# Eight-core MoE + attention + MoE block: five tables that set the instruction order of TensorE, ScalarE and VectorE are replaced

## What was changed

The five tables have new numbers; the functions, their waits, tiles and amounts of work are the same. In the new order TensorE changes between an "up" and a "down" 52 times rather than 100 times. At the start it issues fifteen ups and one down before the down of step 1 (before: twelve ups and one down). Runs of several downs (5 to 8, 17 to 22, 42 to 46, and 54 to 67 at the end) and of several ups (38 to 43, 57 to 60) take the place of much of the one-to-one alternation. ScalarE rounds up four of the five pieces of the weights (`high:1` to `high:4`) later, with squares less delayed before them; VectorE does the weighting of step 1 ahead of `split:1`, `low:1` and `low:2`. The attention of sequence 0 begins at an earlier step on all three engines, and on VectorE the routing of unit 2 comes further ahead of the attention norm of sequence 1.

```diff
 DOWNS_BEFORE = (
-    0, 0, 0, 0, 0, 0, 0, 1, 1, 1, 1, 1, 2, 3, 4, 5, 6, 7, 8, 11, 12, 13, 14, 15, 16, 17, 18, 19, 20,
-    22, 23, 24, 27, 30, 34, 34, 34, 35, 35, 35, 35, 35, 35, 35, 39, 42, 43, 44, 45, 46, 47, 48, 49,
-    50, 51, 52, 53, 54, 55, 56, 57, 58, 59, 60, 61, 62, 63, 64,
+    0, 0, 0, 0, 0, 0, 0, 0, 0, 1, 1, 1, 1, 1, 1, 9, 9, 10, 10, 13, 14, 15, 16, 17, 17, 25, 25, 27,
+    27, 27, 27, 28, 30, 31, 33, 33, 34, 34, 35, 35, 35, 35, 35, 35, 35, 35, 36, 47, 47, 47, 47, 48,
+    48, 49, 50, 51, 51, 51, 51, 51, 51, 52, 52, 53, 53, 53, 54, 54,
 )
 SQUARES_BEFORE = (
-    0, 1, 1, 2, 3, 4, 5, 7, 7, 7, 7, 7, 7, 8, 10, 11, 12, 13, 14, 17, 19, 21, 22, 23, 24, 25, 26,
-    27, 28, 29, 30, 31, 32, 33, 34, 35, 36, 37, 38, 39, 40, 41, 42, 43, 44, 45, 46, 47, 48, 49, 50,
-    51, 52, 53, 54, 55, 56, 57, 58, 59, 60, 61, 62, 63, 64, 65, 66, 67,
+    0, 1, 1, 2, 3, 4, 5, 6, 7, 8, 9, 10, 10, 11, 12, 15, 15, 16, 17, 18, 20, 21, 22, 23, 24, 25, 26,
+    27, 28, 28, 29, 31, 32, 33, 34, 35, 36, 37, 38, 39, 40, 41, 42, 43, 44, 45, 46, 47, 48, 49, 50,
+    51, 51, 52, 53, 55, 55, 56, 57, 58, 59, 60, 61, 62, 63, 64, 65, 66,
 )
 PE_SIDE = {
-    0: "xT:0 router:0", 1: "shared:0", 8: "xT:1", 10: "router:1", 11: "ccT:0", 28: "tables:0", 29: "ccT:1",
-    50: "hT:0", 52: "kv:0 q:0", 56: "shift:0 state:0.0", 57: "state:0.1 sums:0", 58: "outp:0", 61: "atT:0",
-    62: "y:0", 67: "xT:2", 68: "router:2", 75: "hT:1", 77: "q:1 kv:1", 78: "ccT:2", 79: "shift:1", 80: "state:1.0",
-    81: "state:1.1", 82: "sums:1 outp:1", 85: "atT:1", 86: "y:1", 92: "xT:3", 94: "router:3", 105: "ccT:3",
+    0: "xT:0 router:0", 1: "shared:0", 11: "xT:1", 13: "ccT:0", 20: "router:1", 31: "tables:0", 38: "ccT:1",
+    48: "hT:0", 49: "kv:0", 50: "q:0", 52: "state:0.0 state:0.1 shift:0", 54: "outp:0 sums:0", 57: "atT:0",
+    59: "y:0", 66: "xT:2", 67: "router:2", 79: "hT:1", 80: "q:1 kv:1 ccT:2", 81: "shift:1",
+    83: "state:1.0 state:1.1 sums:1", 85: "outp:1", 88: "atT:1", 89: "y:1", 94: "xT:3", 96: "router:3",
+    108: "ccT:3",
 }
 ACT_SIDE = {
-    0: "xT:0 sig:0", 1: "shared:0", 3: "high:0", 5: "high:1", 13: "xT:1", 15: "high:2", 16: "root:0", 17: "high:3",
-    18: "high:4", 19: "sig:1", 26: "sines:0", 33: "tables:0", 34: "root:1", 58: "hT:0", 60: "v:0 keys:0",
-    62: "sq:0", 64: "sums:0", 66: "atT:0", 68: "xT:2 sig:2", 78: "hT:1", 83: "v:1", 84: "root:2 sq:1", 85: "keys:1",
-    88: "sums:1", 90: "atT:1", 95: "xT:3", 97: "sig:3", 108: "root:3",
+    0: "xT:0 sig:0", 1: "shared:0", 3: "high:0", 22: "root:0", 28: "xT:1", 29: "high:1",
+    30: "sig:1 high:2 high:3 sines:0", 31: "high:4", 36: "tables:0", 44: "root:1", 50: "hT:0 v:0 keys:0",
+    53: "sq:0", 54: "sums:0", 57: "atT:0", 68: "xT:2 sig:2", 83: "hT:1", 87: "v:1 root:2", 88: "sq:1", 89: "keys:1",
+    94: "sums:1 atT:1 xT:3", 96: "sig:3", 112: "root:3",
 }
 DVE_SIDE = {
-    0: "norm:0 scale:0.0 scale:0.1 split:0 norm:1 route:0.0",
-    1: "route:0.1 scale:1.0 route:0.2 scale:1.1 route:0.3 low:0 route:0.4 split:1 route:0.5 low:1 low:2",
-    3: "low:3", 4: "low:4", 5: "route:1.0", 6: "route:1.1", 7: "route:1.2", 8: "route:1.3", 9: "route:1.4",
-    10: "route:1.5", 24: "xo:0", 25: "anorm:0.0", 26: "anorm:0.1", 27: "anorm:0.2", 29: "k:0", 30: "q:0 kf:0",
-    32: "qf:0.0 qf:0.1 state:0.0 state:0.1 at:0", 33: "x2:0 norm:2 scale:2.0 scale:2.1",
-    34: "split:2 xo:1 anorm:1.0 route:2.0 anorm:1.1 route:2.1 anorm:1.2 route:2.2 route:2.3 route:2.4 route:2.5 q:1 k:1",
-    36: "kf:1", 37: "qf:1.0", 38: "state:1.0", 39: "qf:1.1", 40: "state:1.1", 44: "at:1",
-    45: "x2:1 norm:3 scale:3.0 scale:3.1", 47: "split:3", 48: "route:3.0", 49: "route:3.1", 50: "route:3.2",
+    0: "norm:0 scale:0.0 scale:0.1 split:0 norm:1 route:0.0 low:0 route:0.1",
+    1: "route:0.2 scale:1.0 route:0.3 scale:1.1 route:0.4 route:0.5", 7: "split:1", 8: "low:1",
+    9: "route:1.0 low:2", 10: "low:3", 11: "route:1.1", 12: "route:1.2", 13: "route:1.3", 14: "route:1.4",
+    15: "low:4", 16: "route:1.5", 20: "xo:0", 21: "anorm:0.0", 22: "anorm:0.1", 23: "anorm:0.2", 25: "k:0 kf:0 q:0",
+    26: "state:0.0", 27: "state:0.1 qf:0.0 qf:0.1 at:0", 29: "x2:0", 30: "norm:2", 31: "scale:2.0", 32: "scale:2.1",
+    34: "split:2 route:2.0 route:2.1 xo:1 route:2.2 anorm:1.0 route:2.3 anorm:1.1 route:2.4 anorm:1.2 route:2.5 q:1 k:1",
+    36: "kf:1", 37: "qf:1.0", 38: "qf:1.1", 39: "state:1.0", 40: "state:1.1", 46: "at:1",
+    47: "x2:1 norm:3 scale:3.0 scale:3.1 split:3", 48: "route:3.0", 49: "route:3.1", 50: "route:3.2",
     51: "route:3.3 route:3.4 route:3.5 xo:2", 68: "xo:3",
 }
```

## What the kernel has to compute

```python
x = x + 0.5 * ffn(layernorm(x))      # router, top 8 of 64 experts, relu^2 experts, shared expert
x = x + attn(layernorm(x))           # 16 heads of 8, rope, Taylor softmax (1 + s + s*s/2)
x = x + 0.5 * ffn(layernorm(x))

def ffn(x):                          # x: 4096 tokens of 128
    # group-limited top-8 routing on sigmoid scores -> combine (tokens x 64)
    for wu, wd, c in zip(up_w, down_w, combine.T):   # 64 experts, inner width 64
        acc = acc + c[:, None] * (relu2(x @ wu) @ wd)
    return acc + relu2(x @ shared_up_w) @ shared_down_w
```

## Where the time went without the edit

| what | value |
|---|---|
| median of 3 executions | 151.25 us (151.23 to 151.34) |
| profiled execution: time, span of the slowest core | 151.1 us, 149.3 us |
| spans of the 8 cores | 148.2 to 149.3 us |
| TensorE matmul busy | 144.4 us (97%) |
| VectorE busy, ScalarE busy | 101.9 us (68%), 97.0 us (65%) |
| share of TensorE in the chain that ended last | 85% |
| granted TensorE clock, mean by core | 0.997 to 1.000 |
| relu (line 374), square (line 379), mean of one | 601 ns, 633 ns |
| weighting (line 393), mean of one | 689 ns |

### Its profile

One profiled execution on the slowest core, in us unless ns is written; L12 is line 12 of the kernel. 1 busy time (PEld: TensorE's weight loads), 2 busy tenths in 40 slices (PEclk: granted clock), 3 DMA queues, 4 the chain that ended last, 5 costly groups with the idle time before them and its releaser, 6 DMA issues.

```text
span 149.3 us, 3066 instructions; the slowest of 8 cores (148.2 to 149.3 us)
## 1 busy us (share of the span) xinstructions
PE 144.4 (97%) x1134; PEld 139.5 (93%) x1134; DVE 101.9 (68%) x361; ACT 97.0 (65%) x181; POOL 8.4 (6%) x32
## 2 busy tenths in 40 slices
PE   7899999999999999999999899999999999999993
PEld 7788969999999999999999799999999999999992
DVE  0868799999666769732487899993878954443541
ACT  3259999999987766400436999103386788777750
POOL 1372000070000000000000000000000000000000
PEclk9999999999999999999999999999999999999999
DMA  4999960000000000000000000000000000000001
GB/s 108 210 275 305 341 247 7 0 0 4 0 0 0 7 0 0 0 0 4 0 0 4 0 0 2 0 4 0 0 0 4 0 30 12 0 0 2 4 0 35
DMA packets 2463, 6.00 MB, mean 40 GB/s; under 512 B 400, under 2 KB 1296, under 8 KB 2448
## 3 DMA queue, kind: packets, MB, share of 16 engines
q1 hardware_dynamic: 2016, 5.52, 12.4%
q10 hardware_dynamic: 432, 0.29, 0.7%
HBM read 5.54 MB, written 0.26 MB: 39 GB/s over the span
## 4 chain that ended last, share of the span: by engine, by line
PE 85%; ACT 7%; DVE 5%; issue 1%; POOL 0%; DVEq 0%; POOLq 0%
PE banks L408 39%; PE banks L365 7%; PE banks L367 7%; PE banks L366 7%; PE banks L361 5%; PE banks L754 4%; PE banks L719 4%; PE banks L972 3%; ACT r L374 2%; PE banks L699 2%; ACT r L379 2%; ACT up_hi L337 1%; PE banks L620 1%; PE banks L471 1%; DVE best_in L507 1%
## 5 line engine op out<-in xcount | busy, mean ns | idle before, releaser
L408 PE MATMUL banks<-down_raw,r 128*128 128x128 f32 x544 | 71.4, 276 | 0.2 <-DVE r L393 0.2
L408 PEld LDWEIGHTS banks<-down_raw,r 128*128 128x128 f32 x544 | 66.4, 191 | 1.6 <-DVE r L393 0.6
L374 ACT ACTIVATE r<-banks 128x512 f32<-128x512 f32 x68 | 40.8, 601 | 28.4 <-PE banks L367 26.7
L393 DVE TENSOR_TENSOR r<-r,root 128x512 f32<-128x512 f32 x64 | 43.1, 689 | 21.5 <-ACT r L379 21.2
L379 ACT ACTIVATE r<-r 128x512 f32<-128x512 f32 x68 | 42.6, 633 | 1.4
L365 PE MATMUL banks<-xT_hi,up_hi 128*128 128x256 f32 x102 | 32.5, 318 | 0.0
L367 PE MATMUL banks<-xT_hi,up_lo 128*128 128x256 f32 x102 | 28.5, 280 | 0.0
L366 PE MATMUL banks<-xT_lo,up_hi 128*128 128x256 f32 x102 | 28.5, 280 | 0.0
L365 PEld LDWEIGHTS banks<-xT_hi,up_hi 128*128 128x128 f32 x102 | 19.4, 190 | 0.0
L366 PEld LDWEIGHTS banks<-xT_lo,up_hi 128*128 128x128 f32 x102 | 19.4, 190 | 0.0
L367 PEld LDWEIGHTS banks<-xT_hi,up_lo 128*128 128x128 f32 x102 | 19.2, 188 | 0.0
(11 more groups left out here) (136 smaller groups left out, 124.6 us busy)
## 6 DMA issues: line engine op xcount, KB each, us to landing
up_raw<-up_w SPq DMA_DIRECT2D x2, 640.0 KB, 10.4
down_raw<-down_w SPq DMA_DIRECT2D x2, 640.0 KB, 13.5
attn_b<-attn_in SPq DMA_DIRECT2D x1, 649.0 KB, 14.9
up_raw<-up_w SPq DMA_DIRECT2D x1, 512.0 KB, 8.1
down_raw<-down_w SPq DMA_DIRECT2D x1, 512.0 KB, 11.8
up_raw<-up_w SPq DMA_DIRECT2D x1, 256.0 KB, 6.8
down_raw<-down_w SPq DMA_DIRECT2D x1, 256.0 KB, 11.5
out<-x SPq DMA_DIRECT2D x2, 128.0 KB, 2.0
```

The lines of the kernel that those rows point to most:

```text
L374: nc.scalar.activation(r[:, n % NR], H[n % NH], ACT.Relu).then_inc(S["relu"], 1)
L393: nc.vector.tensor_tensor(r[:, n % NR], r[:, n % NR], weights, ALU.mult).then_inc(S["weighted"], 1)
L408: i = nc.tensor.matmul(ACC[:, s], r[:, n % NR, k, s * P:(s + 1) * P], down_raw[:, c], start=c == 0 and s == 0, stop=c == NC - 1 and s == B ...
```

## Expected

TensorE was taken to bound the kernel, busy for 144.4 of the 149.3 us span. The terms -0.5 - 0.5 + 0.3 = -0.7 us led from 151.25 to 150.5 us, range 149.8 to 151.6 us.

## Measured

Run time went down by 0.64%.

| | before | after |
|---|---|---|
| median of 4 executions | 151.3 us (151.23 to 151.35) | 150.33 us (150.27 to 150.36) |
| ratio after to before | | 0.9936, 95% interval 0.9918 to 0.9953 |
| span of the profiled execution, slowest core | 149.3 us (core 0) | 148.5 us (core 1) |
| mean span of the 8 cores, profiled execution | 148.9 us | 147.3 us |
| TensorE in the chain that ended last | 85% | 92% |

The kernel is 0.97 us (0.6%) faster. The mean of the cores fell by more than the slowest one did: over four executions 32 cores have a mean of 147.5 us with the new tables, 1.3 us under the 148.88 us of the eight profiled before.

A forecast was written before the change was run, and what follows sets the result against it.

The forecast's parts named there:

- changes between ups and downs cost nothing: On TensorE: alternation takes 1.59 us, rows 0.895 + 0.70 us, so forty-eight changes fewer bring nothing.
- The opening gives 0.5 us: At the down of step 1, about 0.55 us lost waiting for the first routed weighting; 0.5 us taken back.
- The second half gives 0.5 us: At the line 609 transpose, a 0.6 us wait for the attention norm of sequence 1; 0.5 us back.
- 0.3 us of new waits: Short waits in rows of ups: relu and square take over 1.0 us of ScalarE per step, an up 0.70 us.
- The runs of ups and downs do not outrun the other engines: Ups against ScalarE, downs against VectorE in sequence 0's attention: only 0.3 us of new short waits in the sum.
- the way to 152.2 us: Runs outrun ScalarE or VectorE: two or three waits of 0.6 us, the gain gone; slower was given 0.20.

## Afterwards

### Why the prediction was right, and where its account was short

**The main cause.** The kernel went from 151.3 to 150.33 us mainly because TensorE no longer stands still in the opening at two places: at down 0 (the "down" of step 0) for the load of the down weights, and at down 1 for the first routed weighting. The tests ran on two other chips, where most cores were held at a granted clock of 0.81 from 10 to 17 us on and some kept 1.00, so mean spans of cores of one clock are compared. With the opening alone put back to the old order, and everything behind it new, the gain was gone: 148.97 us at full clock, where the old kernel had 148.96 us and the new one, on the first chip, 147.53 us; at the lower clock 171.03 us, against 171.01 and 170.01 us. The opposite run, the old kernel with only the new opening, came to the same 170.01 us at the lower clock. At full clock six of its cores had 148.9 ± 0.3 us, no gain, and that is not explained.

**That changes between ups and downs cost nothing: right.** An up and a down took 1.59 us in alternation and 0.895 + 0.70 us in rows. With the second half alone in the new order, which has 28 of the 48 changes fewer, the mean core was no faster (171.01 against 171.01 us at the lower clock, 149.33 against 148.96 us at the full one).

**The opening gives 0.5 us: right in sign and nearly in size, short in its reason.** The prediction saw one wait, down 1 for the first routed weighting, 0.55 us on core 0, and took the opening ahead of it as unchanged. The slowest core reached the up of step 17 0.6 us earlier, with the three downs that it now does before counted off. But the mean core did so 1.3 us earlier, and its wait was another one. In the profile of before, six of eight cores stood 0.7 to 1.6 us at down 0, until the down weights had landed, and had no wait at down 1. Core 0, the one that I read, was the exception, as its first up ran at half pace (1.81 us, 0.87 us later on) and it came to down 0 after the landing. All cores ended within 1.1 us of each other, so a change that helped one kind only would have gained next to nothing in the time of the slowest core. That the forecast for the slowest core still came out near is in part luck: that core gained 1.1 us between its first up and the up of step 17, and began the first up 0.5 us later. Of the 1.1 us, 0.55 us lie at down 1, and 0.35 us come from ups that follow each other more closely ahead of down 0: those of steps 1 to 6 took 5.62 us on core 0 before, and as many take 5.27 us on the slowest core after.

**Why the slowest core gains less than the mean.** Before, a start at half pace was hidden, since the other cores stood at down 0 meanwhile. With the new tables it shows in full. In the first profile after, the one core with such a start ended at 148.5 us and the others at 146.5 to 147.8 us; with the new kernel on another chip, the one core that began at full pace took 168.8 us and the seven others 170.8 to 171.4 us. The prediction had no term for this.

**Three waits lay one behind the other.** Moving down 0 behind two more ups in the old kernel took the wait for its weights away and made a wait of 1.0 to 2.5 us on seven cores, at the transpose of unit 1, whose normalised rows were not ready: the mean was 149.19 us, not better than 148.96. Putting down 1 back behind twelve ups instead of fifteen in the new kernel made every core wait 1.4 us for the first routed weighting, and cost 1.7 us in the mean (171.67 against 170.01 us). Putting down 0 back early in the new kernel cost 0.95 us in the mean at full clock (148.48 against 147.53 us), or 0.7 us between the profiled cores that began at full pace. The new tables move all three together. ScalarE also has to keep pace with the extra ups: it rounded its large pieces of the weights (1.1 to 1.4 us each) between the relus before, and now does so after the fifteenth relu. What that is worth alone was not tested.

**The second half gives 0.5 us, less 0.3 us of new waits: the net was right, 0.2 us.** The transpose for the attention of sequence 1 gave up its wait of 0.63 us. Against it stand the run of ups ahead of it, where 0.34 us is lost to a relu, and places where an up or a down takes a quarter of a microsecond longer than its pace, as the 1.14 us of the down behind the transpose of unit 2. From the up of step 17 to the last matmul the new order is 0.2 us shorter (115.22 against 115.40 us). No experiment showed this part as a gain by itself: with the opening old and the rest new the same stretch took 115.35 us.

**The runs of ups and downs do not outrun the other engines: right, but for 0.34 us.** Outrunning them was the way to 152.2 us. ScalarE needs 1.15 us for a relu and the square of the same step, and an up takes 0.70 us, but the longest run of ups lost only 0.34 us. How thin that margin is shows where the old and new orders were joined: the joins alone made waits of 0.2 to 1.0 us, up to the size of the whole gain.

**What stays open.** The sum predicted was -0.7 us, and the measured -0.97 us. In the profiled executions the slowest core gained 0.8 us, and which core is slowest differs from one execution to the next. How much of the slowest core's gain is due to down 0 and how much to down 1, at full clock, was not measured. And the old kernel with only the new opening had 148.9 ± 0.3 us on six cores at full clock, where 147.7 was expected; its trace has no such core. If nearly all of the six began at half pace, that would make up most of the difference, but no row shows whether they did.

### What to carry to other kernels

With eight cores, read the waits of all of them before you name the cause: the slowest core of a profile can be the one that does not have the wait that the others have. And a wait that all share can hide a core's slow start: with the wait gone, that core is the one that sets the time. Where an engine's order is the matter, ask for each wait what stands next behind it, for waits in a row must be moved together; down 0 moved alone gained nothing here. An order that is cut from one schedule and joined to another brings waits of its own, so test a part by taking it out as well as by putting it in, and look in the trace for the wait at the join.

### What the runs showed of the hardware

- The first matmuls of a core can run at half their later pace, and cores leave that pace at different moments. The 18 matmuls on a tile of ones that open the kernel took 4.21 us on core 0 and on core 1 before; then the first up took 1.81 us on core 0, where the same work took 0.87 us later on, and 1.08 us with its tail on core 1. One core in eight did this in each of the two first profiles, and on the other chips up to 6 of 8. The granted clock of the windows stays at 1.00 meanwhile on core 0. On one core of the new kernel on another chip it does fall, to 0.50 between 8 and 10 us. Half the pace is what 1.2 GHz would give against 2.4 GHz. The Trainium skill ("TensorE: Matmul & The Clock Gate", Part 1) says that the array starts at half rate and is released by activity, at a moment that varies from run to run; the halved pace agrees with it, and on core 0 the clock column does not show it.
- On two chips the granted clock fell to 0.81 at 10 to 17 us on most cores and stayed there; with the old kernel the mean span of such cores is 171.0 us against 148.96 us. The same page of the Trainium skill (Part 1, "Seeing it yourself") describes a peak-current limiter that takes a whole die to 13/16 of the clock. The 0.81 agrees; that pairs of cores on the same die kept 1.00 for the whole run, as cores 0 and 1 beside 2 and 3 at 0.825 in the profile of the new kernel with the old opening, does not. On the first chip no core of either kernel fell below 0.997.
- The densest openings kept the fewest cores at full clock: 46 of 48 cores of the new kernel did not keep it, and none of 48 kept it with the new opening in the old kernel and the old place of unit 0's residual (with the residual moved as well, 6 of 56 did). With down 1 early, whose wait comes only at 20 us, 2 of 32 escaped the lower clock. Of the old kernel's cores 4 in 10 kept full clock, and 26 of 48 with the old opening in the new kernel. This is a count, not a mechanism shown.
